# One gated cross block on eight cores: fp8 rounding in two VectorE passes, and work moved between the engines

### Which function is being tuned?

```python
def xattn(x, weight):                      # x is the layer norm of x, weight the context
    xq = quant_dequant_act_1x128(x)        # amax of 128 values -> 448, round to float8_e4m3, scale back
    wq = quant_dequant_weight_128x128(weight)
    return einsum('emk,enk->emn', xq, wq)

def h_bitlinear(x, w):
    xq = act_quant(fwht(x))                # Hadamard transform, then 8-bit rounding with one scale per token
    wq = weight_quant(w)                   # clip(round(w / mean|w|), -1, 1) * mean|w|
    return einsum('bsh,oh->bso', xq, wq)

def ffn(h, w_gate, w_up, w_down):
    return h_bitlinear(silu(h_bitlinear(h, w_gate)) * h_bitlinear(h, w_up), w_down)

x = x + tanh(g_xattn[0]) * xattn(layernorm(x), ctx_2048)
x = x + tanh(g_ffn[0]) * ffn(layernorm(x), w_gate, w_up, w_down)
```

### What does the change do?

- fp8 rounding: ScalarE writes the scaled tile to PSUM (x, context 0 and 2; GpSimd scales context 1 and 3 in place) and then the absolute value times 2^20 in bfloat16; VectorE makes two passes of it (largest of that and a constant, added; then subtracted). The sign that this turns is undone in the factor that scales back.
- Mean and variance of x: sums on ScalarE by accumulating activations instead of VectorE's batch statistics; x is kept centred, and the mean is added back later for the output.
- The second layer norm is no longer applied: x minus the first mean goes into the rotation unscaled, code 0 of each row is set to a constant (the mean only falls on it), and the row's scale goes into the later factors.
- x and the context come in contiguous transfers, the context in four instead of two.
- Weights: sums are split anew between ScalarE and VectorE, with the last quarter halved where it arrives; rounding and clamping are split anew, w_up in eight half quarters; GpSimd clamps some.
- All engines get new orders written out step by step; the gate and up products of the first token tile come first, those of the second later; cross sums and most of the last bits go from GpSimd to VectorE; the down product of the second token tile is one of 512 columns, interleaved with transposes; more idle products on TensorE.

```diff
-E4M3_ROUND = 1572864.0
-E4M3_MIN = 2.0 ** -6
+E4M3_STEP = 2.0 ** 20
+E4M3_LEAST = 1.5 * 2.0 ** 14
 E4M3_MAX = 448.0
...
-ROUNDED_BY = (("gpsimd", "gpsimd", "gpsimd", "gpsimd"),
-              ("gpsimd", "gpsimd", "gpsimd", "gpsimd"),
-              ("gpsimd", "gpsimd", "scalar", "scalar"))
-
-SUMMED_BY_VECTOR = ((0, 3), (2, 2))
+CTX_SCALED_BY = ("act", "pool", "act", "pool")
+CTX_RESTORED_BY = ("dve", "pool", "pool", "act")
+OUTPUT_BY = ("dve", "pool")
+LAST_BIT_BY = ("pool", "pool", "pool", "dve")
+Y_KEPT_BY = ("dve", "act", "act", "act")
+
+
+SUMMED_BY = (("scalar", "vector", "scalar", "scalar", "scalar"),
+             ("vector", "scalar", "scalar", "vector", "scalar"),
+             ("scalar", "scalar", "scalar", "scalar", "scalar"))
+ROUNDED_BY = (("gpsimd", "scalar", "scalar", "gpsimd"),
+              ("vector", "scalar", "gpsimd", "scalar", "vector", "vector", "scalar", "scalar"),
+              ("scalar", "gpsimd", "scalar", "gpsimd"))
 
...
-        DOWN = ((0, 0, D), (T - 1, 0, D // 2), (T - 1, D // 2, D // 2))
+        DOWN = tuple((t, 0, D) for t in range(T))
...
+        xu = [bank[1 + t][:, :] for t in range(T)]
+        ctx_u = [bank[3 + k][:, :] if CTX_SCALED_BY[k] == "act" else ctx_sb[:, D * k:D * (k + 1)] for k in range(KB)]
...
-        ORDER = ([("gate", n) for n in range(SEQ - 2)] + [("up", 0), ("gate", SEQ - 2), ("up", 1), ("turn", 0), ("gate", SEQ - 1)]
-                 + [step for n in range(SEQ - 2) for step in (("up", n + 2), ("turn", n + 1), ("had", n))]
-                 + [("turn", SEQ - 1), ("had", SEQ - 2), ("had", SEQ - 1)] + [("z", n) for n in Z_ORDER[:GROUPS]] + [("down", 0)]
-                 + [("z", n) for n in Z_ORDER[GROUPS:]] + [("down", n) for n in range(1, len(DOWN))])
+        GATES = (0, 1, 2, 3, 4, 5, 6, 7)
+        ORDER = (("gate", 0), ("gate", 1), ("gate", 2), ("gate", 3), ("up", 0), ("up", 1), ("up", 2), ("turn", 0), ("turn", 1),
+                 ("up", 3), ("turn", 2), ("had", 0), ("turn", 3), ("had", 1), ("gate", 4), ("had", 2), ("had", 3), ("gate", 5),
+                 ("gate", 6), ("up", 4), ("up", 5), ("up", 6), ("turn", 4), ("turn", 5), ("gate", 7), ("turn", 6), ("had", 4),
+                 ("up", 7), ("had", 5), ("turn", 7), ("had", 6), ("z", 0), ("had", 7), ("z", 2), ("z", 1), ("z", 3), ("down", 0),
+                 ("z", 4), ("z", 6), ("down", 1), ("z", 5), ("z", 7))
...
-                sp.dma_start(x_sb[:, t, :], x[:, t, :]).then_inc(x_loaded[t], 16)
-            for h in range(2):
-
-                half = slice(KB // 2 * h, KB // 2 * (h + 1))
-                sp.dma_start(tiles(ctx_sb[:, :], KB)[:, half, :], ctx_t[:, half, :]).then_inc(ctx_loaded[h], 16)
+                sp.dma_start(x_sb[:, t, :], x[t]).then_inc(x_loaded[t], 16)
+            for k in range(KB):
+                sp.dma_start(tiles(ctx_sb[:, :], KB)[:, k, :], ctx_t[k]).then_inc(ctx_loaded[k], 16)
+            sp.dma_start(had[:, :], hadamard).then_inc(had_loaded, 16)
...
+            def w_clamp(m, i):
+
+                pool.wait_ge(*rounded_by(m, i))
+                pool.tensor_scalar(piece(ternary, m, i), piece(quotient, m, i), 1.0, -1.0, ALU.min, ALU.max).then_inc(ternary_done[m][i], 1)
...
+            def ctx_step(k):
+                own = slice(D * k, D * (k + 1))
+                act.wait_ge(*ctx_scaled_to(k))
+                act.activation(ctx_w[:, own], ctx_u[k], ACT.Abs, scale=E4M3_STEP).then_inc(cw_done, 1)
...
+            def first_total(t):
+
+                act.wait_ge(x_loaded[t], 16)
+                act.activation(x_c[:, t, :], x_sb[:, t, :], ACT.Copy, accum_out=sum1[:, t:t + 1]).then_inc(sum1_done, 1)
+
+            def centred(t):
+
+                act.wait_ge(less1_done, t + 1)
+                act.activation(x_c[:, t, :], x_sb[:, t, :], ACT.Identity, bias=less1[:, t:t + 1]).then_inc(xc_done, 1)
+
+            def first_squares(t):
+
+                act.wait_ge(xc_done, t + 1)
+                act.activation(xv[:, D * t:D * (t + 1)], x_c[:, t, :], ACT.Square, accum_out=square1[:, t:t + 1]).then_inc(square1_done, 1)
...
+            def x_scaled(t):
+
+                act.wait_ge(xscale_done, t + 1)
+                for k in range(KB):
+                    last = act.activation(xu[t][:, P * k:P * (k + 1)], x_c[:, t, P * k:P * (k + 1)], ACT.Copy,
+                                          scale=xscale[:, KB * t + k:KB * t + k + 1])
+                last.then_inc(xv_done, 1)
+
+            def x_step(t):
+                own = slice(D * t, D * (t + 1))
+                act.wait_ge(xv_done, t + 1)
+                act.activation(xw[:, own], xu[t], ACT.Abs, scale=E4M3_STEP).then_inc(xw_done, 1)
...
-            def ctx_exponent(k):
-                own = slice(D * k, D * (k + 1))
-                dve.wait_ge(cv_done, k + 1)
-                dve.tensor_scalar(ctx_mag[:, own].bitcast(I32), ctx_sb[:, own].bitcast(I32), EXPONENT, None,
-                                  ALU.bitwise_and).then_inc(cexp_done, 1)
-
-            def ctx_step(k):
-                own = slice(D * k, D * (k + 1))
-                dve.wait_ge(cexp_done, k + 1)
-                dve.tensor_scalar(ctx_mag[:, own], ctx_mag[:, own], E4M3_MIN, E4M3_ROUND, ALU.max, ALU.mult).then_inc(cmag_done, 1)
...
+                dve.wait_ge(xw_done, t + 1)
+                dve.scalar_tensor_tensor(xu[t], x_part(xw, t), E4M3_LEAST, xu[t], ALU.max, ALU.add).then_inc(xup_done, 1)
 
             def x_codes(t):
                 dve.wait_ge(xup_done, t + 1)
-                dve.tensor_tensor(x_part(xv, t), x_part(xr, t), x_part(xn, t), ALU.subtract).then_inc(xq_done, 1)
...
+            def ctx_up(k):
+                own = slice(D * k, D * (k + 1))
+                dve.wait_ge(cw_done, k + 1)
+                dve.scalar_tensor_tensor(ctx_u[k], ctx_w[:, own], E4M3_LEAST, ctx_u[k], ALU.max, ALU.add).then_inc(cup_done, 1)
+
+            def ctx_codes(k):
+                own = slice(D * k, D * (k + 1))
+                dve.wait_ge(cup_done, k + 1)
+                dve.scalar_tensor_tensor(ctx_sb[:, own], ctx_w[:, own], E4M3_LEAST, ctx_u[k], ALU.max, ALU.subtract).then_inc(cq_done, 1)
...
+                dve.scalar_tensor_tensor(x_c[:, t, :], bank[3 + t][:, :], tg[:, 0:1], x_c[:, t, :], ALU.mult,
+                                         ALU.add).then_inc(xc1_done, 1)
...
-            def second_norm(t):
+            def least_maximum(t):
 
                 dve.wait_ge(rstd2_done, t + 1)
-                dve.wait_ge(attn_done, T)
-                dve.tensor_scalar(h2[:, t, :], x_sb[:, t, :], mv2[:, 2 * t:2 * t + 1], rstd2[:, t:t + 1], ALU.subtract,
-                                  ALU.mult).then_inc(h2_done, 1)
+                dve.tensor_scalar(floor2[:, t:t + 1], var2[:, t:t + 1], rstd2[:, t:t + 1], 1e-5 / C1, ALU.mult, ALU.mult).then_inc(floor2_done, 1)
 
...
+            first_mean(0)
+            x_maximum(0)
+            first_mean(1)
+            first_variance(0)
+            ctx_maximum(0)
+            x_step(0)
+            first_variance(1)
+            x_maximum(1)
+            x_step(1)
+            ctx_maximum(1)
+            ctx_maximum(2)
+            ctx_least(0)
+            ctx_maximum(3)
+            ctx_scale(0)
+            x_up(0)
+            ctx_least(1)
+            x_codes(0)
+            ctx_scale(1)
+            x_up(1)
+            x_codes(1)
+            ctx_up(0)
+            ctx_codes(0)
+            ctx_up(1)
+            ctx_dequantised(0)
+            ctx_codes(1)
+            ctx_up(2)
+            ctx_codes(2)
+            w_abs(0, 1)
+            ctx_up(3)
+            ctx_codes(3)
+            w_scale(0)
+            w_abs(1, 0)
             first_sum(0)
-            w_sum(0)
+            first_sum(1)
             second_statistics(0)
-            w_mean(0)
-            second_norm(0)
-            dve.tensor_scalar(kg, wscale[:, 0:1], C1, None, ALU.mult).then_inc(kg_done, 1)
-            first_sum(1)
...
+            transpose_codes(0)
+            keep_warm(1)
+            w_spread(1)
+            gate(0)
+            gate(1)
+            gate(2)
+            gate(3)
+            up(0)
+            up(1)
+            transpose_codes(1)
+            up(2)
+            transpose_a(0)
+            transpose_a(1)
+            up(3)
+            transpose_a(2)
+            transform(0)
+            transpose_a(3)
+            transform(1)
+            gate(4)
+            transform(2)
+            transform(3)
+            gate(5)
...
+            transpose_z(4)
+            transpose_z(6)
+            down(1, 0)
+            transpose_z(5)
+            down(1, 1)
+            transpose_z(7)
+            down(1, 2)
+            down(1, 3)
 
```

More of the change, by code:

```diff
@@ new lines, in signed, with w_round @@
+            def signed(first, last):
+                pool.wait_ge(had_loaded, 16)
+                for i in range(first, last):
+                    made = pool.tensor_scalar(had_w[:, i, :], had[:, :], float(SIGNS[i]), 0.0, ALU.mult, ALU.add)
+                if last == len(SIGNS):
```

(100 more changed lines are left out.)

967 lines of the change are left out of this document (493 added, 474 removed).

### What did one profiled run look like?

How to read it: one execution, slowest core, us unless ns; L and a number is a source line. 1 busy time by engine, 2 the same in 40 slices (tenths; PEclk the granted TensorE clock), 3 DMA queues, 4 the chain that set the end, 5 groups by cost and what they waited for, 6 DMA issues and landing times.

```text
span 103.1 us, 1165 instructions; the slowest of 8 cores (99.1 to 103.1 us)
## 1 busy us (share of the span) xinstructions
PE 71.9 (70%) x351; PEld 48.1 (47%) x351; DVE 81.9 (79%) x143; ACT 58.6 (57%) x92; POOL 61.7 (60%) x60
## 2 busy tenths in 40 slices
PE   0000124992798985369966999999999869966980
PEld 0000014891632355167742444677867647515760
DVE  1242999999999979934499999989995999999420
ACT  1640064984199902727289799968797268817000
POOL 1044049196579973797049994066999998990000
PEclk9999999999769999955699999999999999999589
DMA  2989999999999999981000000000000000000211
GB/s 49 250 124 350 413 353 296 318 286 324 385 328 331 366 343 334 350 305 51 0 0 3 0 0 0 0 0 0 6 0 0 0 0 3 0 0 0 103 56 51
DMA packets 3032, 14.89 MB, mean 144 GB/s; under 512 B 338, under 2 KB 850, under 8 KB 1490
## 3 DMA queue, kind: packets, MB, share of 16 engines
q1 hardware_dynamic: 2736, 14.68, 43.8%
q10 hardware_dynamic: 290, 0.13, 0.5%
HBM read 14.29 MB, written 0.52 MB: 144 GB/s over the span
## 4 chain that ended last, share of the span: by engine, by line
DVE 50%; PE 23%; POOL 8%; DMA 8%; issue 6%; ACT 1%; SPq 1%; DVEq 0%
PE bank L1081 9%; DMA ctx_sb<-ctx_t_dram 8%; DVE ternary L717 7%; POOL raw L369 5%; PE bank L982 4%; DVE ctx_sb L734 4%; DVE cols L845 4%; PE bank L939 4%; PE bank L983 4%; DVE ctx_mag L633 3%; DVE ctx_sb L645 3%; DVE ternary L620 2%; DVE cam L598 2%; DVE ctx_sb L651 2%; POOL ternary L356 2%
## 5 line engine op out<-in xcount | busy, mean ns | idle before, releaser
L356 POOL TENSOR_SCALAR ternary<-raw,cols 128x2048 int16<-128x2048 f32 x10 | 22.0, 2212 | 9.4 <-DVE cols L708 9.4
L418 ACT ACTIVATE ternary<-raw 128x2048 bf16<-128x2048 f32 x10 | 19.0, 1901 | 7.5 <-DMA raw<-w_gate_dram 7.5
L982 PE MATMUL bank<-had_w,hi 128*128 128x512 f32 (+1 forms) x40 | 15.8, 408 | 1.8 <-DVE lo L768 0.9
L1029 PE MATMUL bank<-ternary,xqT 128*128 128x512 bf16 x64 | 15.5, 380 | 1.7 <-DVE ternary L717 0.9
L983 PE MATMUL bank<-had_w,lo 128*128 128x512 f32 (+1 forms) x40 | 14.8, 383 | 0.0
L717 DVE TENSOR_SCALAR ternary<-ternary 128x2048 bf16<-128x2048 int16 x12 | 12.1, 1042 | 0.0
L376 POOL TENSOR_TENSOR raw<-raw 128x512 f32<-128x512 f32 x7 | 11.1, 1606 | 0.0
L982 PEld LDWEIGHTS bank<-had_w,hi 128*128 128x128 f32 x40 | 8.5, 213 | 3.8 <-DVE lo L768 1.5
L1029 PEld LDWEIGHTS bank<-ternary,xqT 128*128 128x128 bf16 x64 | 5.7, 99 | 8.4 <-issue 1.7
L326 POOL TENSOR_TENSOR ctx_sb<-ctx_sb,ctx_mag 128x512 f32<-128x512 f32 x4 | 6.1, 1515 | 5.3 <-DVE ctx_mag L639 5.3
L964 PE MATMUL bank<-ctx_sb,stage 128*128 128x512 f32 x16 | 8.9, 692 | 0.4 <-DVE ctx_sb L651 0.4
(11 more groups left out here) (110 smaller groups left out, 154.1 us busy)
## 6 DMA issues: line engine op xcount, KB each, us to landing
raw<-w_gate_dram SPq DMA_DIRECT2D x4, 1024.0 KB, 15.1
raw<-w_up_dram SPq DMA_DIRECT2D x4, 1024.0 KB, 24.3
raw<-w_down_dram SPq DMA_DIRECT2D x4, 1024.0 KB, 33.5
ctx_sb<-ctx_t_dram SPq DMA_DIRECT2D x2, 512.0 KB, 8.5
x_sb<-x_dram SPq DMA_DIRECT2D x2, 256.0 KB, 3.7
out_dram<-x_sb SPq DMA_DIRECT2D x1, 256.0 KB, 2.8
out_dram<-x_sb SPq DMA_DIRECT2D x2, 128.0 KB, 2.0
ident<-identity_dram ACTq DMA_DIRECT2D x1, 64.0 KB, 3.5
```

The lines of the kernel that those rows point to most:

```text
L356: pool.tensor_scalar(quarter(quotient, m, k), w, winv[:, m:m + 1], 0.0, ALU.mult, ALU.add).then_inc(rounded["gpsimd"][m], 1)
L418: act.activation(quarter(ternary, m, k), quarter(raw, m, k), ACT.Abs, accum_out=wpart[:, QUARTERS * m + k:QUARTERS * m + k + 1]).then_inc( ...
L982: pe.matmul(dst, hi[:, s, P * i:P * (i + 1)], had_w[:, window:window + n, :], start=first, stop=False)
L1029: last = pe.matmul(dst[:, :], xqT[:, k, P * t:P * (t + 1)], ternary[:, m, at:at + D], start=(k == 0), stop=(k == KB - 1))
```

### How long did it take before?

| | before |
|---|---|
| time, median of 3 runs | 105.03 us (104.84 to 105.32) |
| span of the profiled execution, slowest core | 103.1 us (cores 99.1 to 103.1) |
| busy: TensorE, VectorE, ScalarE, GpSimd | 71.9, 81.9, 58.6, 61.7 us |
| chain of waits that ended last | VectorE 50%, TensorE 23%, GpSimd 8%, DMA 8%, issue 6% |
| read from HBM | 14.29 MB, at over 280 GB/s in most slices up to about 46 us, then none |
| x landed, first tile | 4.1 us after the span's start |
| context landed, from issue | 8.5 us |

### What was predicted before the run?

The prediction took VectorE to bound the kernel up to the feed-forward part. Its terms, 7.2 + 2.6 + 4.4 - 2.1 - 2.5 - 1.5 + 1.9, gave 10.0 us less, 95.0 us, range 90.5 to 99.5 us.

### Did it help?

New time over old: 0.861, so faster.

The changed kernel took 93.16 us in the median of six executions (90.54 to 94.67), the kernel before 105.17 us (104.78 to 105.67); the ratio is 0.861 (95% interval 0.857 to 0.866), which is 90.6 us for 105.17 us. The core span is 100.6 us before (from the kernel before as it was run beside the experiments, 100.5 to 100.6 us on three chips) and 88.2 us changed, 12.4 us less. The forecast was 95.0 us, range 90.5 to 99.5.

What follows compares the result with a forecast made beforehand.

Steps and rivals of the forecast that it cites:

- bound by VectorE ahead of the feed-forward part: From the context's maxima until attention is ready, the chain of waits stays on VectorE; gate products start some 9.6 us sooner.
- The rounding: Ahead of the attention: two VectorE passes per tile instead of four, 9.0 us in place of 16.2 us, 7.2 us less.
- VectorE's diagonals gone: Ahead of the feed-forward part: the VectorE diagonals go to GpSimd, 2.6 us less.
- one more sum ahead: One more sum over w_up stands ahead of the first residual sum, 2.1 us more.
- waits for ScalarE: Ahead of the gate products: scaling and Abs passes put on ScalarE must sometimes be waited for, estimated 2.5 us more.
- The second layer norm: Ahead of the gate products: its norms are dropped because its scale folds into later factors, 4.4 us less.
- The feed-forward part up to the first down product: Feed-forward part: VectorE's exchanged work about even, the new order costs an estimated 1.5 us in waits.
- The tail: End of the kernel: the second token tile uses 16 products of 512 columns, not 32 of 256, 1.9 us less.
- The rival: Feed-forward part: fixed orders make VectorE the single limit, TensorE stalls, its clock drops; 106.5 us, chance of slower 0.05.

### Why was the prediction right, and where its steps missed?

The main cause of the measured gain: the way to the first gate product was one chain, mostly of VectorE passes, and two parts of the change cut it. With the second layer norm put back alone the cores took 6.7 us more (94.9 against 88.2 us), with the fp8 rounding in four VectorE passes again 5.4 us more (93.6 us), with both 11.0 us more (99.15 us), out of 12.4 us that the whole change brought (100.6 us before). About 2 of the 6.7 us are TensorE's clock, which falls in the waits for the norm, as read off cores of unlike clock.

- That the kernel before is bound by VectorE ahead of the feed-forward part, and that most of the gain is to be had there: right. The first gate product moved from 52.8 to 39.8 us on the slowest cores of the two profiles, and from 52.4 to 38.6 us in the median of the cores, 13.8 us where 9.6 us had been forecast. Behind it nothing is gained on balance: 1.6 us gained up to the first down product, and 2.1 us lost from there to the end.
- The rounding, 16.2 us of four-pass work to become 9.0 us, with VectorE's diagonals gone (2.6 us), one more sum ahead (2.1 us) and waits for ScalarE (2.5 us): 5.2 us net. The first residual sum started 4.4 us sooner on the slowest cores (30.7 instead of 35.1 us) and 6.2 us sooner in the median (29.4 instead of 35.7 us). The mechanism was right, the net about right. VectorE's waits for ScalarE were 1.8 us instead of 2.5 us: 0.72 us for absolute values and 1.11 us for the last sum of w_gate. In the changed kernel those sums, on ScalarE, carry most of the chain of waits from 21 to 27.6 us, so more VectorE passes dropped there would gain little; this was not tested.
- The second layer norm, forecast at 4.4 us for two passes of 2.21 us: this term was mis-sized. It is worth 6.7 us. The forecast counted only the passes. Behind the norm also stood, for each token tile, the inverse root on GpSimd (0.56 us) and the waits around it, so that TensorE idled 3.2 and 1.9 us with the norm back and its clock fell in the rotation, to 0.81 on one core and to 0.61 on another. These two cores had the same passes and waits in the same execution, their rotations took 4.7 and 6.2 us, and they ended at 92.8 and 94.9 us; over all executions the cores of the higher clock ended 2.5 us sooner. Holding GpSimd still beside the norm passes took the second from 2.12 to 0.55 us (the first had 0.55 us anyway) and gave back about 2 of the 6.7 us. The rest, the wait for the statistics and the root, was not taken apart further.
- The clock was missing from the sum. On the slowest core of the kernel before the rotation's products took 0.43 us, with the granted clock at 0.55 over that stretch (0.75 on four cores, 1.00 on three), and about 0.24 us in the changed kernel at full clock (2.4 GHz) on all cores. It is no gain of the added idle products: without any idle product the rotation was as fast, and the cores took 88.7 us, 0.5 us more. Nor was it worth much by itself: the kernel before, with its rotation held at full clock by more idle products, gained 0.6% (ratio 0.994, 0.989 to 0.999). Its first gate product came 1.5 us sooner on the slowest core, but only part of the cores had anything to gain there, and on more of them than before the last products ran at the lower clock. It came with the shorter waits and counts where they have been cut.
- The feed-forward part up to the first down product, where waits of the new order were to cost 1.5 us: it gained 1.6 us (35.4 us before, 33.8 us after, on all eight cores of each profile). Moving cross sums and last bits to VectorE did no harm up to this point. No run isolated which of the orders did it; it stays open.
- The tail, where 16 wide products in place of 32 narrow ones were to save 1.9 us: this step failed. The price was taken from two pieces of the chain of waits, 3.45 us for 16 wide products and 5.31 us for 32 narrow ones, and their difference is the clock: the narrow ones ran on that core at a granted clock of 0.54 for 3.1 us, and took 3.65 us on the six cores of full clock. With the narrow form put back in the changed kernel the cores took 0.1 to 0.8 us more, and at a like clock the last piece took 2.27 us in both forms.
- The tail itself became longer, which nothing in the forecast had: from the first down product to the end it is 13.3 us before and 15.4 us after in the median of the cores (15.0 and 15.2 us on the slowest ones). In the changed order the products of the second token tile lie between transposes that wait for VectorE's last sums, ScalarE's rounding and VectorE's conversion, and TensorE stands idle 1.7, 0.4, 0.7 and 0.2 us in front of them. Whether another order would win the 2.1 us back was not tested.
- The rival, a feed-forward part so dense that all is given back, did not occur.

The sum of 10.0 us stands against 12.4 us of core span and 14.6 us of time (105.17 us times 1 less 0.861). By stages, in the medians of the cores, it was 5.2 us forecast and 6.2 measured up to the first residual sum, 4.4 and 7.3 up to the first gate product, 1.5 lost and 1.6 gained up to the first down product, 1.9 gained and 2.1 lost behind it. The norm and the clock that came with it were too small, the feed-forward term had the wrong sign, and the tail's 1.9 us did not exist. That the measured 90.6 us lie just inside the range, whose lower end is 90.5 us, is in part luck, as the tail's error of 4 us works against the others.

### What carries over to other kernels?

When a pass is dropped from a chain, count with it what stood around it: the small operation that fed it, the engine change on the way, the slowing beside GpSimd, and the clock of the next products. Before the difference of two product times is taken as the price of a form, read the clock of both stretches, and look at the other cores: here 32 narrow products took 5.3 us on the slowest core and 3.65 us on most, 16 wide ones 3.6 us. When stages are compared, take the median of the cores, as the slowest core of a profile may have its own low clock in one stage. Idle products for the clock are worth a test without them: when the true waits are short, they may bring nothing.

### What did the runs show of the hardware?

- The same VectorE pass (two factors per row, 128x512 in float32, SBUF to SBUF) took 0.55 us alone and 2.12 us beside GpSimd's clamp, nearly four times as long, while passes with one source in PSUM kept to 0.69 us beside GpSimd.
- TensorE's products kept their full-clock durations through gaps of 0.8 us and less without any filling; behind waits of 3.2 and 1.9 us close together the rotation stood at 0.81 on one core and 0.61 on another of the same execution. Without idle products 16 float32 products of 128 columns from 15.2 us on, the first longer stretch of work on TensorE, took 421 ns each, at the lower level, though the record of the granted clock shows 1.00 there, so durations are the surer sign. The Trainium skill, page "TensorE: Matmul & The Clock Gate", section "Part 1: The HAM clock gate (the "warmup" mystery)", says that the reduced clock is the default and that activity lifts it, which agrees.
- At a like clock products of 256 columns in bfloat16 took half as long as those of 512: 32 in 3.65 us and 16 in 3.62 us at full clock, 16 and 8 in 2.27 us each at 0.81.
- A mask of the exponent (128x512) took 0.64 to 0.68 us from PSUM and 0.42 us from SBUF.
